# Attention scores of two heads in turn, each over 64 of the 128 rows of the array, with half the key copies

## The edit

Two heads, one with its channels in partitions 0 to 63 and one in 64 to 127, are now done together: both masks, then for each of the four sequences one product over the lower 64 rows for one head and one over the upper 64 for the other, each into its own bank. A key copy is now shared by two heads, since each reads only its half: H/2 copies a quad instead of H, two instead of four of them ahead of the first scores. The score banks become four instead of three. In the loop the scores of the next two heads come before the transposes of every even head. The heads are processed in the order 0, H/2, 1, H/2+1, and so on; the columns of the value weights and the rows of the output weights are permuted on the host to match.

```diff
--- before.py
+++ after.py
@@ -748,9 +748,38 @@
 ATT_SEMS = "scores_done scores_used probs_ready pt_done pt_used pv_done o_used".split()
 
 
-def att_tensor(pe, q, ps, a, H, dh, G, mask, score_banks=(0, 1, 6), others=None, before_scores=None, before_values=None):
+TILE_BANKS = (0, 1, 6, 7)
+
+
+def in_tiles(H, dh):
+
+
+    held = H // 2
+    return [s % 2 * held + s // 2 for s in range(H)]
+
+
+def att_tensor(pe, q, ps, a, H, dh, G, mask, score_banks=(0, 1, 6), others=None, before_scores=None, before_values=None, tiled=False):
 
     NS = len(score_banks)
+
+    def scores_of_two(h):
+
+
+        if before_scores:
+            before_scores(h)
+        if h >= NS:
+            pe.wait_ge(q["scores_used"], h - NS + 2)
+        banks = [ps[:, score_banks[(h + e) % NS], :] for e in range(2)]
+        for e in range(2):
+            pe.matmul(banks[e], mask[0], mask[1], start=True, stop=False)
+        for b in range(QB):
+            tok = slice(b * T, (b + 1) * T)
+            for e in range(2):
+                group, kept = e, h // 2
+                rows = slice(64 * group, 64 * group + 64)
+                ins = pe.matmul(banks[e][:, tok], a["qT"][rows, 0, tok], a["kz"][rows, kept, tok], start=False, stop=(b == QB - 1))
+                if b == QB - 1:
+                    ins.then_inc(q["scores_done"], 1)
 
     def scores(h):
         bank = ps[:, score_banks[h % NS], :]
@@ -786,12 +815,17 @@
                             start=(g == 0 and b == 0), stop=(g == G - 1 and b == QB - 1))
         ins.then_inc(q["pv_done"], 1)
 
-    for h in range(NS - 1):
-        scores(h)
+    if tiled:
+        scores_of_two(0)
+    else:
+        for h in range(NS - 1):
+            scores(h)
     for h in range(H):
         if others:
             others(h)
-        if h + NS - 1 < H:
+        if tiled and h % 2 == 0 and h + 2 < H:
+            scores_of_two(h + 2)
+        if not tiled and h + NS - 1 < H:
             scores(h + NS - 1)
         transposed(h)
         if h >= 1:
@@ -860,9 +894,9 @@
         done += 1
 
 
-def att_buffers(s, H, dh, G, width=T):
+def att_buffers(s, H, dh, G, width=T, keys=None):
     return dict(
-        qT=s.sb("qT", [P, H * dh // P, QT]), kz=s.sb("kz", [P, H, QT]), vo=s.sb("vo", [P, QB, H, dh + 1]),
+        qT=s.sb("qT", [P, H * dh // P, QT]), kz=s.sb("kz", [P, keys or H, QT]), vo=s.sb("vo", [P, QB, H, dh + 1]),
         prob=s.sb("prob", [P, NPR, QB, width]), pT=s.sb("pT", [P, 2, QT]), mx=s.sb("mx", [P, 2, QB]),
         rec=s.sb("rec", [P, QB, G]), osb=s.sb("osb", [P, QB, H * dh]), oT=s.sb("oT", [P, H * dh // P, QT]),
     )
@@ -885,7 +919,8 @@
     with ExitStack() as ctx:
         s = Scope(nc, ctx, kind)
         W, rows = d["weights"].W, d["weights"].rows
-        a = att_buffers(s, H, dh, G, width)
+        held = 64 // dh if kind != "cross1" else H
+        a = att_buffers(s, H, dh, G, width, held)
         a["ident"] = ident
         xq = s.sb("xq", [P, QB, C])
         xT = s.sb("xT", [P, QT])
@@ -1145,7 +1180,7 @@
                         else:
                             mask = (k["identb"][:, :], bc(k["masks"][:, 0:P].unsqueeze(1), [P, QB, P]))
 
-                        att_tensor(pe, q, ps, a, H, dh, G, mask, before_scores=lambda h: pe.wait_ge(q["kz_ready"], h + 1))
+                        att_tensor(pe, q, ps, a, H, dh, G, mask, TILE_BANKS, before_scores=lambda h: pe.wait_ge(q["kz_ready"], h // 2 + 1), tiled=True)
                         pe.wait_ge(q["o_used"], H // G)
                         pe.wait_ge(q["pt_used"], H)
                         bank = ar.fill(pe)
@@ -1247,7 +1282,7 @@
                             dve.wait_ge(q["d_used"], kT_at)
                         else:
                             dve.wait_ge(q["a_used"], 2)
-                        for h in range(4):
+                        for h in range(2):
                             split(h)
                         bank = dr.take(dve).rearrange("p (b h d) -> p b h d", b=QB, h=H)
                         bv = bc(rows[:, 0, :].rearrange("p (h d) -> p h d", h=H).unsqueeze(1), [P, QB, H, dh])
@@ -1260,12 +1295,12 @@
                         ins.then_inc(q["d_used"], 1)
 
                     def others(h):
-                        if kind != "cross1" and h + 4 < H:
-                            split(h + 4)
+                        if kind != "cross1" and h < held - 2:
+                            split(h + 2)
                         if before:
                             finish_before(h)
 
-                    att_vector(dve, ch, q, ps, a, H, dh, G, null, (0, 1) if null else (0, 1, 6), others)
+                    att_vector(dve, ch, q, ps, a, H, dh, G, null, (0, 1) if null else TILE_BANKS, others)
             s.barrier()
 
         run(0, True, False, KC == 2)
@@ -2226,9 +2261,16 @@
         quantised_mlp_phase(nc, k, mlp, out)
 
 
-def head_rows(H, dh):
-
-    return (np.arange(P)[:, None] // dh == np.arange(H)[None, :]).astype(np.float32)
+def slot_rows(dh):
+
+
+    return (np.arange(P)[:, None] % 64 // dh == np.arange(64 // dh)[None, :]).astype(np.float32)
+
+
+def head_columns(H, dh):
+
+
+    return np.concatenate([np.arange(h * dh, (h + 1) * dh) for h in in_tiles(H, dh)])
 
 
 def chunked(a):
@@ -2274,12 +2316,16 @@
     d["mask_t"] = i["mask_BxS2_fk1"].T
     d["mask_r"] = i["mask_BxS2_fk1"].reshape(-1)
     ws, bs = i["L0_xattn_W_src"].T, i["L0_xattn_b_src"]
-    d["c0_w"] = np.concatenate([i["L0_xattn_W_tgt"].T, chunked(ws[:, :C]), chunked(ws[:, C:]), chunked(i["L0_xattn_W_out"].T),
-                                i["L0_xattn_b_tgt"][:, None], bs[:C, None], head_rows(8, 16)], 1)
-    d["c0_rows"] = np.stack([bs[C:], i["L0_xattn_b_out"]])
+    by_tile = head_columns(8, 16)
+    out0 = i["L0_xattn_W_out"].T
+    out0 = np.concatenate([out0[:C], out0[C:][by_tile]], 0)
+    d["c0_w"] = np.concatenate([i["L0_xattn_W_tgt"].T, chunked(ws[:, :C]), chunked(ws[:, C:][:, by_tile]), chunked(out0),
+                                i["L0_xattn_b_tgt"][:, None], bs[:C, None], slot_rows(16)], 1)
+    d["c0_rows"] = np.stack([bs[C:][by_tile], i["L0_xattn_b_out"]])
     wa, ba = i["L1_attn_w_attn"].T, i["L1_attn_b_attn"]
-    d["ca_w"] = np.concatenate([wa, i["L1_attn_w_proj"].T, ba[:C, None], ba[C:2 * C, None], head_rows(16, 8)], 1)
-    d["ca_rows"] = np.stack([ba[2 * C:], i["L1_attn_b_proj"]])
+    by_tile = head_columns(16, 8)
+    d["ca_w"] = np.concatenate([wa[:, :2 * C], wa[:, 2 * C:][:, by_tile], i["L1_attn_w_proj"].T[by_tile], ba[:C, None], ba[C:2 * C, None], slot_rows(8)], 1)
+    d["ca_rows"] = np.stack([ba[2 * C:][by_tile], i["L1_attn_b_proj"]])
     wkv = i["L1_xattn_Wkv"]
     d["c1_w"] = np.concatenate([i["L1_xattn_Wq"], chunked(wkv[:, :1024]), chunked(wkv[:, 1024:]), chunked(i["L1_xattn_Wout"])], 1)
     d["c1_rows"] = np.stack([i["L1_xattn_ln_scale"], i["L1_xattn_ln_bias"]])
```

## What the kernel has to compute

```python
# first cross attention, then causal attention, each followed by a layernorm of x + block
x = _layernorm(x + _L0_xattn_ref(ctx_2048, x, mask_BxS2_fk1, mask_BxS2_fk1, L0_xattn_W_src, L0_xattn_b_src, L0_xattn_W_tgt, L0_xattn_b_tgt, L0_xattn_W_out, L0_xattn_b_out), axis=-1)
...
def _L1_attn_ref(hidden_states, w_attn, b_attn, w_proj, b_proj):
...
    w = jax.nn.softmax(w, axis=-1)
    attn = jnp.einsum('bhnm,bhmd->bhnd', w, v)
    attn = attn.transpose(0, 2, 1, 3).reshape(B, S, E)
    return attn @ w_proj.T + b_proj
```

## Where the time went without the edit

| what | value |
|---|---|
| time, median of 3 runs (us) | 2665.76 (2665.0 to 2667.36) |
| profiled execution: time, span (us) | 2661.7, 2659.9 |
| TensorE busy over the span | 77% |
| VectorE busy over the span | 73% |
| ScalarE busy over the span | 52% |
| 1067 to 1280 us (cross0 and the start of the local phase): PE, DVE busy (us), granted clock | 160.68, 134.59, 0.81 |
| 1750 to 1906 us (causal): PE, DVE busy (us), granted clock | 137.35, 101.49, 0.92 |
| key copies, `kz`: count in cross0 and causal, each | 32 and 64, 0.48 us |

### One profiled run, no edit

The page is one execution under the profiler, slowest core; times in us unless marked ns, Lnnn a source line. Parts: engine busy times, 40 slices in busy tenths (PEclk is TensorE's granted clock), DMA queues, the critical chain, the costliest instruction groups (busy, mean ns, idle before and its releaser), DMA issues. The chain is left out here.

```text
span 2659.9 us, 32490 instructions
## 1 busy us (share of the span) xinstructions
PE 2036.7 (77%) x10241; PEld 1306.7 (49%) x10254; DVE 1940.1 (73%) x3534; ACT 1384.2 (52%) x2434; POOL 1268.6 (48%) x1171
## 2 busy tenths in 40 slices
PE   4888887888888873876899988698798999553551
PEld 1333333333333323773666666587676676432451
DVE  3899999999999996557988784566554464644658
ACT  4777776777777741223555553243353453234662
POOL 3899999999999993007655550100011111100001
PEclk7999999999999997787999998798799999755995
DMA  3444444444444431001000000100000000000000
GB/s 117 145 143 145 143 159 143 143 160 144 143 146 153 143 111 40 24 1 43 1 1 1 14 1 1 50 1 0 9 9 1 9 8 1 1 0 0 1 0 16
DMA packets 44247, 157.90 MB, mean 59 GB/s; under 512 B 3520, under 2 KB 5312, under 8 KB 43840
## 3 DMA queue, kind: packets, MB, share of 16 engines
q1 hardware_dynamic: 44096, 156.07, 17.4%
HBM read 153.96 MB, written 2.10 MB: 59 GB/s over the span
## 5 line engine op out<-in xcount | busy, mean ns | idle before, releaser
L581 POOL TENSOR_TENSOR m_hc<-m_h,m_rows 128x512 f32<-128x512 f32 x512 | 650.9, 1293 | 37.9 <-DVE m_h L524 26.0
L635 PE MATMUL m_ps<-m_hc,ident 128*128 128x512 f32 x1024 | 542.0, 638 | 85.2 <-POOL m_hc L581 68.4
L524 DVE TENSOR_TENSOR_SCAN m_h<-m_dA,m_ps 128x512 f32<-128x512 f32 x336 | 398.0, 1201 | 38.8 <-PE m_ps L651 34.7
L635 PEld LDWEIGHTS m_ps<-m_hc,ident 128*128 128x128 f32 x1024 | 182.5, 200 | 338.4 <-POOL m_hc L581 215.1
L601 ACT ACTIVATE m_dA<-m_dt,m_A 128x508 f32<-128x508 f32 x336 | 236.0, 714 | 72.9 <-DVE m_h L524 71.0
L571 POOL TENSOR_TENSOR m_dBu<-m_dtu,m_rows 128x512 f32<-128x512 f32 x176 | 230.9, 1312 | 2.8 <-POOLq L79 2.8
L524 DVE TENSOR_TENSOR_SCAN m_h<-m_ps,m_dBu 128x512 f32<-128x512 f32 x176 | 213.4, 1212 | 0.5 <-POOL m_dBu L571 0.4
L1902 PE MATMUL q_ps<-q_junk,q_bits 128*128 128x256 bf16 x800 | 120.2, 310 | 118.9 <-DVE q_junk L1937 118.9
L512 DVE TENSOR_TENSOR m_ps<-m_ps,m_rows 128x512 f32<-128x512 f32 x256 | 178.4, 697 | 16.4 <-PEq L79 3.9
L1177 POOL TENSOR_TENSOR cross_nullpart<-cross_prob,cross_nv 128x260 f32<-128x260 f32 x64 | 40.3, 629 | 307.5 <-DVE cross_osb L835 176.9
L844 DVE TENSOR_REDUCE cross_mx<-cross_ps 128x4 f32<-128x512 f32 x96 | 65.9, 687 | 127.6 <-PE cross_ps L764 127.4
(11 more groups left out here) (344 smaller groups left out, 4759.7 us busy)
## 6 DMA issues: line engine op xcount, KB each, us to landing
m_rows<-m_rows_dram SPq DMA_DIRECT2D x128, 1024.0 KB, 5.3
cross_ctq<-in_ctx SPq DMA_DIRECT2D x8, 512.0 KB, 4.2
w_W<-in_c_w SPq DMA_DIRECT2D x1, 3072.0 KB, 9.6
m_taps<-in_mamba_taps SPq DMA_DIRECT2D x4, 512.0 KB, 7.7
m_Wp<-in_mamba_w SPq DMA_DIRECT2D x4, 443.0 KB, 6.5
f_Wq<-in_f_w SPq DMA_DIRECT2D x2, 768.0 KB, 8.0
f_Wr<-in_f_w SPq DMA_DIRECT2D x2, 580.0 KB, 6.0
X<-in_x SPq DMA_DIRECT2D x1, 1024.0 KB, 4.7
```

Of the source, the lines that this page charges most:

```text
L524: dve.tensor_tensor_scan(h[:, g % H_SLOTS, :], decay_of(g), term_of(g), 0.0, ALU.mult, ALU.add).then_inc(q["scan_done"], 1)
L581: pool.tensor_tensor(hc[:, g % 6, :], h[:, g % H_SLOTS, :], row_of(g, 1), ALU.mult).then_inc(q["hc_done"], 1)
L635: pe.matmul(ps[:, g % MC, :], ident[:, :], hc[:, g % 6, :], start=(i < MC), stop=(i >= NK - MC)).then_inc(q["acc_done"], 1)
```

## Measured

The kernel now needs 0.73% more time.

The changed kernel took 2687.07 us (2683.65 to 2690.72) against 2666.56 us for the kernel before: a ratio of 1.0073, 95% interval 1.0058 to 1.0088. It is slower by 20 us, where 14 us less was forecast.

The account below looks back on a forecast made before the run. TensorE was taken to set the pace in the causal phase and first cross attention once a quad is under way. 18.6 - 4 - 1 gave 13 to 14 us less: 2652 us, 8 in 10 between 2642 and 2660.

Parts of the forecast that it names:

- The saving of the halves: Causal phase and first cross attention: masks and scores of two heads take TensorE 1.62 us instead of 2.20, 0.58 less a pair.
- sixteen products: Local attention: two masks, then sixteen half-height products in turn, 1.62 us together, taken as the model for a pair.
- the 18.6 us of the forecast: Gain counted for 32 pairs, from the third on: 6 in each causal quad, 2 in each cross quad; upper bound 28 us.
- The strongest opposing case of the forecast: Halves not side by side: a pair keeps 2.2 us, pauses and later first reduction add 9 us, 2675 us; slower given 0.04.
- The clock was put at nothing: Causal and cross phases: durations read from the traces, with no term for a change of TensorE's clock.
- The order was priced at 5 us: Costs set against the gain: 4 us for the later first reductions and 1 us for the middle normalisation of causal quads.
- a quad's first reduction: Start of each quad: it waits for two heads' scores, 1.62 us instead of 1.10; 8 x 0.5 = 4 us back.
- the wait behind the middle normalisation: Middle of a causal quad: VectorE late by 0.3 us more than the shorter TensorE pass covers; 1 us back.
- The key copies were given nothing: 48 key copies of 0.48 us each go, leaving VectorE where it is not the limit; counted as no gain.

## Afterwards

### Why the prediction was wrong

The kernel was forecast 14 us faster and came out 20 us slower. The main cause is TensorE's granted clock, which falls to half behind one pause a quad: with this pause alone filled with unused products the changed kernel took 2665.5 us instead of 2687, level with the kernel before. That it was level and not faster is due to waits that the new order brings; they and the rest of the order's price came to 25 us, as much as the half-height products save. Ratios below are to the kernel before.

**The saving of the halves was right at full clock.** The forecast took from the local attention, where half-height products were in use already, that masks and scores of two heads would take 1.62 us instead of 2.20. (What it called sixteen products are sixteen records, two to each of eight products.) They took 1.61 us, and two heads passed in 4.21 us instead of 4.70. That gives 0.5 us a pair, a little under the 0.58 of the forecast. With the pause filled by mask products, the halves with their half of the key copies were worth 25 us over the same order at full height (1.0002 against 1.0094). That is more than the 18.6 us of the forecast, which had left out the first two pairs of each quad. The strongest opposing case of the forecast, that the halves would not run side by side, did not occur. The time ended on that side for another reason.

**The clock was put at nothing and cost 19 to 24 us. This is the main step that failed.** The forecast took all durations at full clock and gave no reason for it. Ahead of the second head's transposes TensorE waits for VectorE and ScalarE. In the kernel before one head's scores were still issued in this gap; the new order issues four heads' scores ahead of the first transposes and they take less time, so the pause grew from 1.13 to 2.23 us, once a quad (in the first quad of each phase from nothing to 1.06). Windows of the changed kernel's first causal quad, with the pause, the fall and what followed (length, TensorE's busy time, weight loads, VectorE, ScalarE, GpSimd, then the granted clock, DMA share and GB/s):

```profile
1728.00:1732.00 4.00, 2.40 (x25) 1.92 (x21) 3.93 (x8) 1.97 (x4) 0.00 (x0) 0.97 0.00 0
1732.00:1736.00 4.00, 4.00 (x24) 2.94 (x25) 2.35 (x5) 1.50 (x3) 0.00 (x0) 0.50 0.00 0
1736.00:1740.00 4.00, 4.00 (x22) 4.00 (x20) 2.53 (x5) 2.15 (x4) 0.00 (x0) 0.50 0.00 0
...
1748.00:1752.00 4.00, 4.00 (x24) 2.94 (x25) 0.74 (x2) 0.00 (x0) 0.00 (x0) 0.50 0.00 0
```

A stretch with 2.40 of 4 us busy, then 20 us at half clock with TensorE busy throughout. This is the longest of the eight quads. The second causal quad, with the pause of 2.23 us, got its clock back sooner:

```profile
1786.00:1790.00 4.00, 1.84 (x21) 1.39 (x20) 3.90 (x14) 0.71 (x2) 1.25 (x2) 0.98 0.00 0
1790.00:1794.00 4.00, 3.40 (x14) 2.59 (x14) 3.93 (x10) 2.12 (x4) 0.02 (x1) 0.50 0.00 0
1794.00:1798.00 4.00, 4.00 (x33) 3.75 (x33) 2.59 (x6) 1.62 (x3) 0.00 (x0) 0.67 0.00 0
1798.00:1802.00 4.00, 4.00 (x43) 3.46 (x42) 2.58 (x5) 2.02 (x4) 0.00 (x0) 1.00 0.02 4
```

The clock fell behind this pause in all eight quads of the changed kernel, for 3 to 7 us in five of them, 13 to 14 in two and 20 in one. The kernel before has no fall there in any of its eight; the first causal quad:

```profile
1703.00:1707.00 4.00, 3.52 (x28) 3.30 (x29) 2.96 (x6) 0.63 (x1) 0.00 (x0) 0.99 0.24 94
1707.00:1711.00 4.00, 4.00 (x33) 3.73 (x34) 3.90 (x8) 2.21 (x4) 0.00 (x0) 1.00 0.00 2
1711.00:1715.00 4.00, 4.00 (x38) 3.94 (x37) 3.72 (x7) 2.32 (x4) 0.00 (x0) 1.00 0.00 0
```

That the pause is the trigger was shown by filling it. Eight mask products a quad, their result unused, brought the kernel from 2687 to 2665.5 us, level with the kernel before (ratio 1.0002, 0.9992 to 1.0012). Eight half-height products brought it to 2663.6 us (0.9983, 0.9973 to 0.9992). In both, the clock stayed full behind this place in all eight quads. So 19 to 24 us of the outcome (1.0073 less 1.0002 or 0.9983) are the clock behind this pause. The Trainium skill, "TensorE: Matmul & The Clock Gate", section "HAM oscillation — how this bites in real kernels", tells of waits that let the clock fall so that the next stretch of work starts slow. The trace agrees about the fall, with 2.23 us of waiting ahead of a stretch at 0.50.

That a stream with half-height products makes the way back harder was shown by running the two halves one behind the other. At 92% busy (72.36 of 78.44 us) the clock of a causal quad was 0.59, and the kernel took 2766 us. The same order at full height took 2696 us, with a clock of 0.85 over the causal phase, and where its clock fell behind the same pause it was back within 3 to 4 us. Filling the pause was worth 19 us or more with the halves and 5 us, with overlapping intervals, at full height (1.0114 to 1.0094). How much a half-height product does for the clock stays open, and so does whether the height or the change of form that comes with it keeps the clock low. In the pause a half-height product did as much as a full one.

**The order was priced at 5 us and cost 25 with the pause filled.** The kernel before with the new order alone, at full height, took 2696 us (ratio 1.0114), and 2694 us (1.0094) with the pause filled. The forecast saw that a quad's first reduction now waits for two heads' scores, and gave 0.5 us a quad for it. That was about right in the changed kernel: from the first mask to the second head's transposes a causal quad took 6.74 us instead of 6.33. It put the wait behind the middle normalisation at 0.3 us, for the causal phase alone. That was the wrong place to look: in the cross attention no scores are left to cover it. TensorE's waits for the exponential in the first cross attention were, first before and then after (total us, times, longest):

```profile
PE cross_ps L773 <- ACT cross_prob L812: 3.6, 7, 1.1
```

```profile
PE cross_ps L802 <- ACT cross_prob L846: 15.9, 12, 2.2
```

One of them, ahead of the seventh head, in a quad at full clock, and what VectorE did before it:

```profile
1153.63 0.26 DVE L867 RECIPROCAL cross_rec<-cross_ps 128x16 f32<-128x16 f32 x1 [2.99 <-PE cross_ps L814]
...
1153.91 0.96 PE L814 MATMUL cross_ps<-cross_vo,cross_pT 128*128 128x17 f32 x8
1153.92 0.42 DVE L869 TENSOR_TENSOR cross_osb<-cross_ps,cross_rec 128x256 f32<-128x256 f32 x1
...
1156.39 0.66 PE L802 MATMUL cross_ps<-ident,cross_prob 128*128 128x128 f32 x4 [1.51 <-ACT cross_prob L846]
```

There VectorE has stood 2.99 us for the values of the fourth head, which the new order puts behind the last pair of scores. It then has to divide, reduce and subtract before the exponential can start. The kernel before waited 0.44 us at this head. With the order at full height and the pause filled, a cross quad was 2.4 to 3.1 us longer up to the seventh head's transposes, and a causal quad 1.5 to 1.9 us from the first mask to the last transposes (7.76 to 45.11 us before, 9.45 to 48.31 us then, counted from the third quad's start). Over eight quads that is some 18 us, an estimate. The two stages together grew by 24 us in that run's trace. In the cross attention part of the rest is clock again: in the changed kernel with mask products in the pause, it is down to half from about the seventh head's wait of 1.51 us on in all four quads, where in the kernel before it fell only behind the last head's transposes. Against the kernel before, that one gained 6.2 us in the causal phase and lost 7.8 us in the cross attention.

**The key copies were given nothing, and are worth a little.** VectorE's busy time in the two stages fell from 232 to 213 us, where it is mostly not the limit. But two copies fewer stand ahead of the values that the first mask of a quad waits for. In the third causal quad TensorE's wait there, first before and then after:

```profile
1806.72 0.38 PE L762 MATMUL causal_ps<-masks,identb 128*128 128x512 bf16 x1 [1.46 <-issue]
```

```profile
1835.09 0.59 PE L774 MATMUL causal_ps<-masks,identb 128*128 128x512 bf16 x2 [0.83 <-issue]
```

In the fourth it is the same, in the first two 0.83 us before and after, and in the cross attention it shrank by some 0.4 us a quad. Together that is some 3 us, an estimate, and part of the 25 us above.

The ledger by measured ratios, in us of 2665: the order alone +30. The halves and half the copies on top of it bring it to +20, a gain of 11. Without the low clock behind the pause the order is +25 and the gain 25 (1.0094 to 1.0002), which leaves nothing. The forecast had 18.6 for the gain, 5 for the order and nothing for the clock.

### What to carry to other kernels

A faster TensorE step that is not the limit everywhere turns into idleness where another engine is. Look for the longest pause it creates and read the granted clock behind it, because all that the products save can be spent there. Before a forecast, list for each pause of a stage what work fills it now, and where the new order puts that work. Products that use half the array save time when two of them run side by side. A stream full of them should not be let fall to the low clock, since it may stay there while busy. A few unused products in the pause are a cheap guard: here they brought 19 to 24 us with the halves, and 5 us at full height.

### What the runs showed of the hardware

- Sixteen f32 records of 64 rows took 1.09 us with the halves in turn, 1.64 us one half behind the other, and 1.78 us over 128 rows. The Trainium skill, "TensorEngine Tiling (Array Packing)", section "Theoretical Speedup", gives up to 2x for 64 rows; here it was 1.78 / 1.09 = 1.63.
- From the first of two masks to the first product 0.52 us pass with the halves and 0.43 us at full height, so about 0.09 us more for the change of form. The same page says under "Key Properties" that a change of tiling mode drains the engine; the trace agrees with 0.09 us for it.
- The clock stayed at half for 20 us with TensorE busy throughout, in one quad of a stream with half-height products in turn, and to the end of five of eight quads with the halves one behind the other (54 of 57 us busy in one of them). With the halves in turn it came back within 3 to 14 us in the other seven quads. The Trainium skill, "TensorE: Matmul & The Clock Gate", section "Part 1: The HAM clock gate", says that the clock follows how busy the engine has been recently. For full-height products that agrees with 0.64 and then 0.93 in the two windows behind the fall. For a stream with half-height ones the measurement can differ, and it decides: being busy by the profile did not always bring the clock back.
